# Cross-attention block with mixed adapters on one core: weights and adapters on ScalarE's DMA queue, four adapter buffers, a K stack copied by batch

### What does this kernel compute?

```python
attn = softmax1(where(mask, -max, (LN(x) @ Wq) @ (ctx @ Wk).T / sqrt(32)))   # softmax with one extra zero column
x = x + tanh(g_xattn) * ((attn @ (ctx @ Wv)) @ Wproj + bproj)
# FFN: a weighted sum of the chosen adapters, applied once
W = sum_k weights[k] * ffn_W[ids[k]];  b = sum_k weights[k] * ffn_b[ids[k]]
x = x + tanh(g_ffn) * (LN(x) @ W.T + b)
```

### What was edited?

The context, the weights and the adapters are loaded by ScalarE's instruction stream from its own DMA queue, the adapters through four buffers instead of two (which lie over memory that is used later or was used before). The ids are first loaded into SBUF and read there. The first x chunk comes in four transfers. The K stack is copied for one batch at a time, the second after chunk 0's Q copies. In the set-up, half of the K weight's reordering goes from ScalarE to VectorE, the split of Wq is done block by block, the scaling of Wproj goes from VectorE to GpSimd, both V products come before the first scores, and adapter 1 is added before them. `k_hi`, `k_lo` and `b_rows` get other addresses. The diff, cut to its core:

```diff
@@ -245,55 +256,50 @@
 ...
-            def load_adapter(k):
-                a = sp.value_load(ids[k:k + 1].unsqueeze(0), min_val=0, max_val=ffn_w.shape[0] - 1)
-                if k >= 2:
-                    sp.wait_ge(s_wmix, 2 * (k - 1))
-                sp.dma_start(w_raw[k % 2][:], ffn_v[bass.ds(a, 1)].rearrange(
-                    "o p t d -> (o p) t d")).then_inc(s_w[k % 2], 16)
+            def stack_keys(b):
+                part_of = slice(b * KB, (b + 1) * KB)
+                for block_no, part in enumerate((k_hi, k_hi, k_lo)):
+                    sp.dma_start(k_stack[D * block_no:D * block_no + D, :, part_of, :].bitcast(F32),
+                                 part[:, part_of, :].bitcast(F32)).then_inc(s_kst[b], 16)
+
+            def load_adapter_bias(k):
+                a = sp.value_load(ids_sb[0:1, k:k + 1], min_val=0, max_val=ffn_w.shape[0] - 1)
                 sp.dma_start(b_rows[k:k + 1, :], ffn_b[bass.ds(a, 1), :]).then_inc(s_b, 16)
 ...
+            sp.dma_start(ids_sb[:], ids.unsqueeze(0)).then_inc(s_ids, 16)
             sp.dma_start(ident_sb[:], eye[:, :]).then_inc(s_ident, 16)
-            sp.dma_start(ctx_sb[:], ctx_in.rearrange("b p d -> p b d")).then_inc(s_ctx, 16)
-            wkv_v = wkv.rearrange("(k p) n -> p k n", p=P)
-            sp.dma_start(wkv_raw[:, :, 0:C], wkv_v[:, :, 0:C]).then_inc(s_wkv, 16)
-            load_x(0, 0)
-            sp.dma_start(wq_raw[:], wq.rearrange("(k p) n -> p k n", p=P)).then_inc(s_wq, 16)
-            sp.dma_start(wkv_raw[:, :, C:2 * C], wkv_v[:, :, C:2 * C]).then_inc(s_wv, 16)
-            load_mask(0, 0)
+            for t in range(T):
+                sp.dma_start(xin[:, t, :], x_v[0, 0][:, t, :]).then_inc(x0_in[t], 16)
             sp.dma_start(gates[:, 0:1], g_attn.partition_broadcast(P)).then_inc(s_gates, 16)
             sp.dma_start(gates[:, 1:2], g_ffn.partition_broadcast(P)).then_inc(s_gates, 16)
             sp.dma_start(mix[:], weights.partition_broadcast(P)).then_inc(s_gates, 16)
             sp.dma_start(mix_rows[:], weights.rearrange("(k o) -> k o", o=1)).then_inc(s_gates, 16)
             sp.dma_start(bias_p[:], bproj.partition_broadcast(P)).then_inc(s_gates, 16)
-            sp.dma_start(wp_raw[:], wproj.rearrange("(k p) n -> p k n", p=P)).then_inc(s_wp, 16)
+            load_mask(0, 0)
+            sp.wait_ge(xt_mm, 4)
+            load_x(0, 1)
+            sp.wait_ge(s_khi, KB)
+            sp.wait_ge(s_klo, KB)
+            stack_keys(0)
+            sp.wait_ge(s_wql, KB)
+            copy_q(0, 0)
+            copy_q(0, 1)
             sp.wait_ge(mask_ready, 1)
             load_mask(0, 1)
-            sp.wait_ge(xt_mm, 4)
-            load_x(0, 1)
-            load_adapter(0)
-
-            sp.wait_ge(s_khi, KB)
-            sp.wait_ge(s_klo, KB)
-            for block_no, part in enumerate((k_hi, k_hi, k_lo)):
-                sp.dma_start(k_stack[D * block_no:D * block_no + D, :, :, :].bitcast(F32),
-                             part[:].bitcast(F32)).then_inc(s_kst, 16)
-            sp.wait_ge(s_wqs, 2)
-            for g in range(KB):
-                copy_q(0, g)
-                if g == 1:
-                    load_adapter(1)
-            for k in (2, 3, 4):
-                load_adapter(k)
+            copy_q(0, 2)
+            copy_q(0, 3)
+            stack_keys(1)
+            sp.wait_ge(s_ids, 16)
+            for k in range(NK):
+                load_adapter_bias(k)
 
             def step(i, k, before=True, after=True, ahead=True):
                 s = 2 * i + k
 ...
                     if not before and g == 2:
                         sp.wait_ge(s_v, B)
+                        sp.wait_ge(s_kst[0], 16 * 3)
+                        sp.wait_ge(s_kst[1], 16 * 3)
                         load_res(0, 0)
                         sp.wait_ge(s_wpl, 1)
                         load_res(0, 1)
 ...
@@ -366,6 +372,9 @@
 ...
+            pool.wait_ge(s_tanh, 1)
+            pool.wait_ge(s_wp, 16)
+            nc.gpsimd.tensor_scalar(wp_raw[:], wp_raw[:], tanh_g[:, 0:1], None, ALU.mult).then_inc(s_wpg, 1)
             rstd_x(1)
             for t in range(T):
                 norm_x(1, t)
 ...
@@ -453,17 +462,31 @@
 ...
+            def load_adapter(k):
+                a = act.value_load(ids_sb[0:1, k:k + 1], min_val=0, max_val=ffn_w.shape[0] - 1)
+                act.dma_start(w_raw[k % 4][:], ffn_v[bass.ds(a, 1)].rearrange(
+                    "o p t d -> (o p) t d")).then_inc(s_w[k % 4], 16)
+
+            act.dma_start(ctx_sb[:], ctx_in.rearrange("b p d -> p b d")).then_inc(s_ctx, 16)
+            wkv_v = wkv.rearrange("(k p) n -> p k n", p=P)
+            act.dma_start(wkv_raw[:, :, 0:C], wkv_v[:, :, 0:C]).then_inc(s_wkv, 16)
+            act.dma_start(wq_raw[:], wq.rearrange("(k p) n -> p k n", p=P)).then_inc(s_wq, 16)
+            act.dma_start(wkv_raw[:, :, C:2 * C], wkv_v[:, :, C:2 * C]).then_inc(s_wv, 16)
+            act.dma_start(wp_raw[:], wproj.rearrange("(k p) n -> p k n", p=P)).then_inc(s_wp, 16)
+            act.wait_ge(s_ids, 16)
+            for k in range(3):
+                load_adapter(k)
             for b in range(B):
                 act.wait_ge(s_ctxt_mm, b + 1)
                 nc.scalar.copy(ctx_t[:, :, b * M:b * M + M],
                                bank[4 + b][:].rearrange("p (k n) -> p k n", k=KB)).then_inc(s_ctxt, 1)
             act.wait_ge(s_wkv, 16)
+            for k in range(KB // 2):
+                nc.scalar.copy(wk_sb[:, k, :].rearrange("p (g d h) -> p g h d", h=HG, d=D),
+                               wkv_raw[:, k, 0:C].rearrange("p (g h d) -> p g h d", h=HG, d=D)).then_inc(s_wk, 1)
+            act.wait_ge(s_wq, 16)
             for k in range(KB):
-                last = nc.scalar.copy(wk_sb[:, k, :].rearrange("p (g d h) -> p g h d", h=HG, d=D),
-                                      wkv_raw[:, k, 0:C].rearrange("p (g h d) -> p g h d", h=HG, d=D))
-            last.then_inc(s_wk, 1)
-            act.wait_ge(s_wq, 16)
-            nc.scalar.copy(by_channel(wq_hi[:]), by_head(wq_raw[:])).then_inc(s_wqs, 1)
+                nc.scalar.copy(by_channel(wq_hi[:, k:k + 1, :]), by_head(wq_raw[:, k:k + 1, :])).then_inc(s_wqh, 1)
             xt_high(0, range(T))
             act.wait_ge(s_gates, 80)
 ...
@@ -471,15 +494,17 @@
 ...
+            load_adapter(3)
             for g in range(KB):
                 q_high(0, g, g)
-                if g == 1:
-                    act.wait_ge(setup_v, 3)
-                    nc.scalar.copy(wp_hi[:], wp_raw[:]).then_inc(s_wph, 1)
+            act.wait_ge(s_wpg, 1)
+            nc.scalar.copy(wp_hi[:], wp_raw[:]).then_inc(s_wph, 1)
             value(0)
+            value(1)
+            act.wait_ge(s_wmix, 2)
+            load_adapter(4)
             exponentials(0, 0, True)
             exponentials(0, 1, True)
-            value(1)
 
 ...
                             move_probs(j)
+                        if not before and j in (2, 4, 6):
+                            act.wait_ge(s_wmix, j + 2)
+                            load_adapter(4 + j // 2)
 ...
         @block.vector
         def _(dve):
             def stats_x(c, t):
-                dve.wait_ge(x_in, 16 * c + 16)
+                if isinstance(c, int) and c == 0:
+                    dve.wait_ge(x0_in[t], 16)
+                else:
+                    dve.wait_ge(x_in, 16 * c)
 ...
@@ -578,7 +609,7 @@
 ...
-                    dve.wait_ge(s_w[k % 2], 16 * (k // 2) + 16)
+                    dve.wait_ge(s_w[k % 4], 16 * (k // 4) + 16)
 ...
@@ -626,9 +657,15 @@
 ...
             for t in range(T):
                 stats_x(0, t)
-            dve.wait_ge(s_wqs, 1)
-            nc.vector.tensor_tensor(by_channel(wq_lo[:]), by_head(wq_raw[:]), by_channel(wq_hi[:].bitcast(F32)),
-                                    ALU.subtract).then_inc(s_wqs, 1)
+            dve.wait_ge(s_wkv, 16)
+            for k in range(KB // 2, KB):
+                nc.vector.tensor_copy(wk_sb[:, k, :].rearrange("p (g d h) -> p g h d", h=HG, d=D),
+                                      wkv_raw[:, k, 0:C].rearrange("p (g h d) -> p g h d", h=HG, d=D)).then_inc(s_wk, 1)
+            for k in range(KB):
+                dve.wait_ge(s_wqh, k + 1)
+                nc.vector.tensor_tensor(by_channel(wq_lo[:, k:k + 1, :]), by_head(wq_raw[:, k:k + 1, :]),
+                                        by_channel(wq_hi[:, k:k + 1, :].bitcast(F32)),
+                                        ALU.subtract).then_inc(s_wql, 1)
 ...
@@ -640,25 +677,23 @@
 ...
-            dve.wait_ge(s_wp, 16)
-            nc.vector.tensor_scalar(wp_raw[:], wp_raw[:], tanh_g[:, 0:1], None, ALU.mult).then_inc(setup_v, 1)
             q_low(0, 0, 0)
+            q_low(0, 1, 1)
             for t in range(T):
                 stats_x(1, t)
-            q_low(0, 1, 1)
+            q_low(0, 2, 2)
             mix_adapter(0, 0)
             mix_adapter(0, 1)
+            q_low(0, 3, 3)
             dve.wait_ge(s_wph, 1)
```

(54 more changed lines are left out.)

### What does the profiler show before the change?

How to read it: one execution, slowest core, us unless ns; L and a number is a source line. 1 busy time by engine, 2 the same in 40 slices (tenths; PEclk the granted TensorE clock), 3 DMA queues, 4 the chain that set the end, 5 groups by cost and what they waited for, 6 DMA issues and landing times.

```text
span 543.7 us, 11282 instructions
## 1 busy us (share of the span) xinstructions
PE 491.2 (90%) x3018; PEld 388.4 (71%) x3018; DVE 342.1 (63%) x1584; ACT 354.4 (65%) x1301; POOL 311.5 (57%) x309
## 2 busy tenths in 40 slices
PE   2890669889999999969999999999999999989997
PEld 2660446558887878858887888888888888767686
DVE  2642487877676667736685767666776666557463
ACT  4520467698777687648775877777777876678500
POOL 0630236486759385725658474938583855467652
PEclk9996795799999999999999999999999999989999
DMA  8599968987455675554546845577555655520002
GB/s 308 189 190 134 204 197 247 237 213 136 60 77 84 133 178 79 84 99 156 75 60 99 206 88 78 83 155 158 77 84 103 132 78 79 98 78 25 36 19 77
DMA packets 38953, 66.51 MB, mean 122 GB/s; under 512 B 7272, under 2 KB 7400, under 8 KB 38896
## 3 DMA queue, kind: packets, MB, share of 16 engines
q1 hardware_dynamic: 38896, 65.90, 59.1%
HBM read 30.76 MB, written 8.39 MB: 72 GB/s over the span
## 4 chain that ended last, share of the span: by engine, by line
PE 75%; DMA 9%; SPq 5%; DVE 3%; issue 3%; POOL 3%; ACT 1%; DVEq 0%; POOLq 0%; ACTq 0%
PE bank L726 17%; PE bank L728 15%; PE bank L727 15%; PE bank L840 9%; PE bank L750 8%; PE bank L764 6%; DMA q_stack<-q_hi 4%; DMA w_raw<-in_L_ffn_W 3%; PE bank L778 3%; SPq L249 3%; PE bank L734 2%; DMA xin<-in_x 2%; SPq L245 2%; POOL xin L339 1%; DVE scores L566 1%
## 5 line engine op out<-in xcount | busy, mean ns | idle before, releaser
L345 POOL TENSOR_TENSOR probs<-probs,z_inv 128x512 f32<-128x512 f32 x128 | 142.6, 1115 | 167.0 <-DVE z_inv L574 166.7
L438 ACT ACTIVATE probs<-scores,neg_max 128x129 f32<-128x129 f32 x512 | 200.3, 398 | 22.1 <-DVE neg_max L566 21.3
L566 DVE CUSTOM_DVE_ANT_0 scores<-bank,mask_bf 128x128 f32<-128x128 f32 x512 | 118.0, 287 | 64.8 <-PE bank L750 57.6
L492 ACT COPY probs_t<-bank 128x512 f32<-128x512 f32 x128 | 74.3, 581 | 63.4 <-PE bank L840 63.4
L750 PEld LDWEIGHTS bank<-k_stack,q_stack 96*128 96x128 f32 x512 | 76.9, 197 | 33.6 <-issue 23.3
L438 ACT ACTIVATION_READ_ACCUMULATOR probs<-scores,neg_max 128x1 f32 x512 | 98.7, 193 | 0.0
L750 PE MATMUL bank<-k_stack,q_stack 96*128 96x128 f32 x512 | 77.3, 276 | 17.8 <-DMA q_stack<-q_hi 16.9
L840 PE MATMUL bank<-ident_sb,probs 128*128 128x128 f32 x512 | 82.9, 286 | 7.1 <-POOL probs L345 7.0
L840 PEld LDWEIGHTS bank<-ident_sb,probs 128*128 128x128 f32 x512 | 55.8, 145 | 8.8 <-POOL probs L345 8.1
L726 PE MATMUL bank<-wp_hi,o_hi 128*128 128x512 f32 x128 | 54.0, 422 | 5.0 <-DVE o_lo L597 5.0
L726 PE MATMUL bank<-xn_hi,wq_hi 128*128 128x512 f32 x128 | 57.8, 452 | 0.5 <-DVE xn_lo L550 0.5
(11 more groups left out here) (74 smaller groups left out, 770.4 us busy)
## 6 DMA issues: line engine op xcount, KB each, us to landing
q_stack<-q_hi SPq DMA_DIRECT2D x64, 256.0 KB, 6.7
xin<-in_x SPq DMA_DIRECT2D x8, 1024.0 KB, 7.6
w_raw<-in_L_ffn_W SPq DMA_DIRECT2D x8, 1024.0 KB, 9.3
q_stack<-q_lo SPq DMA_DIRECT2D x32, 256.0 KB, 5.7
xres<-in_x SPq DMA_DIRECT2D x8, 1024.0 KB, 5.5
out<-xres SPq DMA_DIRECT2D x32, 256.0 KB, 6.3
wkv_raw<-in_L_xattn_Wkv SPq DMA_DIRECT2D x2, 1024.0 KB, 9.4
wq_raw<-in_L_xattn_Wq SPq DMA_DIRECT2D x1, 1024.0 KB, 10.6
```

What stands on the lines that cost most here:

```text
L345: nc.gpsimd.tensor_tensor(probs[j % 4][:, :, 0:M], probs[j % 4][:, :, 0:M], z_inv[:, j % 4, :].unsqueeze(2).to_broadcast([P, HG, M]), ALU. ...
L438: last = nc.scalar.activation(probs[j % 4][:, h, :], scores[j % 2][:, h, :], ACT.Exp, bias=neg_max[:, j % 4, h:h + 1], scale=-1.0, accum_o ...
L492: nc.scalar.copy(probs_t[j // 2 % 2][:, :, at:at + P], bank[PT_BANK[j % 2]][:].rearrange("p (h n) -> p h n", h=HG)).then_inc(pt_ready, 1)
L566: last = nc.vector.tensor_tensor_reduce(out=scores[j % 2][:, h, 0:M], in0=bank[S_BANK[j % 2]][:, h * M:h * M + M], in1=mask_bf[(k + c) % 2 ...
```

### How long did it take before?

| | |
|---|---|
| time, median of 3 runs | 543.38 us (541.24 to 544.73) |
| the profiled execution: span | 543.7 us |
| TensorE matmul busy | 491.2 us, 90% |
| ScalarE busy | 354.4 us, 65% |
| VectorE busy | 342.1 us, 63% |
| GpSimd busy | 311.5 us, 57% |
| DMA queue of the program | 65.90 MB, 59.1% of 16 engines |
| chain that ended last | TensorE 75%, DMA 9%, SyncE's queue 5% |

### What was predicted before the run?

Copies into the stacked operands and adapter loads bound the start, TensorE from 130 us. A gain of 32 us, cut by ScalarE and DMA limits to 17 to 27, taken as 21: 543.4 - 21 = 522 us, range 511 to 534.

### Faster or slower?

New time over old: 1.006, so slower.

| kernel | median, us | ratio to the kernel before (95% interval) | span profiled, us |
|---|---|---|---|
| before | 543.81 (20 runs) | 1 | 543.7 |
| changed | 547.96 (20 runs) | 1.006 (1.003 to 1.0089) | 546.3 |

The change made the kernel slower by 0.6%, about 3 us, where 21 us less had been forecast. (The ratio leaves disturbed executions out, so it is not the quotient of the medians.) Executions of one kernel spread by several microseconds here, so the profiled span alone says little; the order of events inside it says more. First the timeline of the changed kernel (start us, duration us, engine, line, operation, tile, and in brackets the idle time before it and what ended it). `ACTq` is ScalarE's instruction stream while it issues DMAs.

What follows compares the result with a forecast made beforehand.

Steps and rivals of the forecast that it cites:

- the way not to be faster: Set-up: four of ScalarE's big issues stall 2.41 us, Q copies crawl, set-up 10 us later, 548 us; slower by over 1% 0.04.
- First scores at 44 us, a gain of 13: Start of chunk 0 on TensorE: less queued ahead of the Q copies brings first scores from 57.42 to 44 us.
- The two adapter waits (18.9 us) mostly go: Chunk 0's chain of waits: four buffers mostly remove two adapter loads holding it for 8.88 and 9.98 us.
- A chunk that took 66 us can save about 15: Limit in chunk 0: ScalarE has about 50 us of work there, so only about 15 us can be saved.
- DMA engines still carry the same bytes: Limit from 30 to 122 us, near full share except 70 to 90: surely saved only some 9 and some 8 us.
- 32 us: Gain before limits: first scores 13 us earlier, plus the two adapter waits of 18.9 us mostly gone.
- The floor of about 50 us for chunk 0: ScalarE's work in chunk 0, about 50 us against an average of 44 us per chunk.
- From chunk 1 on nothing changed: After the start: from 130 us on TensorE sets the pace and nothing changes.
- The gap in DMA traffic at 20 to 30 us: Set-up: three adapters (3 MB) asked for at the start fill this gap, where DMA share is only 0.44.

### Why was the prediction wrong?

**Main cause of the result.** The change does take traffic away from ahead of the Q copies (the copies of Q's parts into the stack that the first scores need), but it gives the gain back twice before VectorE starts on the first unit of chunk 0. ScalarE is held 11.24 us issuing three 1 MB adapter loads behind 4.5 MB already asked for on the same queue, so its copies, and all set-up behind them, start late. And on VectorE Wproj's low part and adapter 1 now stand ahead of the first unit. With the three loads issued after the split of Wq instead, the ratio to the kernel before was 0.9899; with the first units put ahead of that work instead, 0.9981; with both, 0.9833 (0.9784 to 0.9882). The change as made stood at 1.006.

These two account for half of the miss. In ratios to the kernel before, 522 us is 0.961 and 1.006 was measured; of the 0.045 between them, the two moves give back 0.023. The other half is a forecast that was too high in itself: the waits for adapters, priced at 18.9 us before a limit cut the sum, were worth next to nothing, and chunk 0 did not get shorter.

**ScalarE as the issuer.** The prediction named this as the way not to be faster (four slow issues, Q copies that crawl, set-up 10 us late, 548 us) and gave the whole of "not faster" a chance of 0.12. That the median came out at 547.96 is in part luck: two issues stalled for 3.94 us and one for 1.94, ScalarE's first copy came 12 us late and the first queries 5.9, but the Q copies did not crawl (the first scores came earlier than before), and the order on VectorE, which that case does not name, did the rest. The price per issue was read from one row of the profile before, 2.41 us for SyncE's issue behind 4.5 MB; here a 1 MB load took 3.94 us to issue, twice, and then 1.94:

```profile
5.96 3.94 ACTq L467
...
10.61 3.94 ACTq L467
...
15.25 1.94 ACTq L467
```

(the chain of waits of the changed kernel: start us, duration us). The row was there, and the same situation was being built: five large transfers queued, three more behind them, on an engine that has work to do. That wait stood in the sum at nothing; it should have been a term of it, not only the alternative. The Trainium skill, "DMA: Bandwidth & Descriptors", section "Issuing engines are not separate DMA queues", calls the sequencer's time for an issue usually small relative to the DMA itself. The traces agree with the loads moved behind the split of Wq, where 2.5 of the 4.5 MB had landed (0.39 to 0.40 us, of 9.0 to 14.3 us from issue to landing), and not with the loads early, where 0.5 MB had landed (3.94 us, of 18.0 us for the first).

**"First scores at 44 us, a gain of 13".** Measured: 52.03 us, a gain of 5.4; with the adapter loads moved, 46.00, and 45.72 with both moves. The relief of SyncE's queue was sized about right once ScalarE was no longer held: copying both halves of the K stack ahead of the Q copies again brought the first scores from 45.72 to 49.36 us and the ratio from 0.9833 to 0.9944. The step failed in taking the first scores for the start of chunk 0. What counts is when VectorE takes the first unit, and that went from 61.64 to 63.68. The diff shows the reason: `wp_lo` and `mix_adapter(1)` now precede `mask_scores(0, 0, 0)`, 4.8 us of VectorE's work, with a wait for a copy on ScalarE before it.

**"The two adapter waits (18.9 us) mostly go".** This term read durations on the chain of waits as time that would be saved. On the chain, 8.88 and 9.98 us are the time that the loads were under way; in the same span VectorE, which needs them, idled for them 4.6 us in all. Leaving out six of the eight adapter loads in the kernel before moved its time by only 0.56% (ratio 0.9944), and shortened chunk 0 from 62.2 to 58.1 us, at a granted clock of 0.91 instead of 0.83. In the changed kernel these waits did go, and chunk 0 became less than 1 us shorter.

**"A chunk that took 66 us can save about 15"; "DMA engines still carry the same bytes".** These limits cut 32 us to between 17 (9 and 8) and 27 (13 and 15 make 28). Neither was the one that holds. The floor of about 50 us for chunk 0 was ScalarE's busy time alone; measured chunk 0s lie between 56.8 and 63.8 us whatever was taken out. TensorE, which the prediction left out there, is the busiest engine of chunk 0: 49.5 of the 61 us from 64 to 125 us in the changed kernel, against 45.4 for ScalarE. One unforeseen part: GpSimd's divisions mostly take 1.99 us there against 1.04 us in the steady state, and with the additions cut to 8 columns they took 1.04 us and chunk 0 lasted 56.8 us. The rest stays open. A low granted clock may have a part: it averaged 0.79 over those 61 us, between the full 2.4 GHz and the half level of 1.2 GHz (0.50 from 88.9 to 92.8 us), at which nine query matmuls stood 0.43 us apart instead of 0.23. No run took the clock apart from the waits.

**Right.** From chunk 1 on nothing changed: it took 419.7 to 421.3 us to the end in all kernels, as foreseen. The gap in DMA traffic at 20 to 30 us was filled, its share going from 0.44 to 0.92.

### What carries over to other kernels?

An engine that computes should not issue large loads into a queue that is already full ahead of its own first work: put them where more of what stands ahead has landed, or, which no run here tried, on an engine with nothing else to do. The length of a DMA on the chain of waits is not what its removal saves; ask how long its consumer idles for it, here 4.6 us for 18.9 us of chain, and what paces the stage once it is gone. When a transfer comes earlier, follow it through every engine's program order to the first unit of the next stage: work moved ahead of that unit can eat the whole lead.

### What did the runs show of the hardware?

- Issuing a 1 MB load from ScalarE took 3.94 us with 4.5 MB already asked for on the same queue and 0.5 MB of them landed, and 0.39 to 0.40 us from 14.87 us on, when 2.5 MB had landed. What stands behind the issues in the engine's program waits for them: the activation table load, at 0.73 us in the kernel before, ran at 17.23 us.
- A GpSimd tensor_tensor of 128x512 took 1.99 us in chunk 0, where VectorE adds 128x1024 tiles with two SBUF inputs in 1.25 us each, and 1.04 us once these were 8 columns wide. The long ones began 0.16 to 0.17 us behind an addition (84.70 behind 84.53 us); the first two of chunk 0, with no addition beside them, took 1.04 us. The Trainium skill, "SBUF — State Buffer", section "SBUF: two separate sides", says that VectorE with two SBUF inputs and GpSimd share a port pair as an exclusive lock, so that one blocks for the other's whole instruction. The traces agree: the division grew by 0.95 us and ended 0.9 us behind the addition, close to its own 1.04 us.
- The 20 executions of the changed kernel took 540.93 to 550.39 us, and by and large the longer ones had the lower granted clock: 0.971 in the shortest, 0.953 to 0.956 in the five above 549 us. A span of one execution can't carry a difference of 3 us.
